# A quantised gated feed-forward layer, unrolled into one-tile periods with three tiles in flight

**Trace summary.** How to read it: one execution, slowest core, us unless ns; L and a number is a source line. 1 busy time by engine, 2 the same in 40 slices (tenths; PEclk the granted TensorE clock), 3 DMA queues, 4 the chain that set the end, 5 groups by cost and what they waited for, 6 DMA issues and landing times. The chain is left out here.

```text
span 2525.8 us, 42467 instructions
## 1 busy us (share of the span) xinstructions
PE 2227.8 (88%) x17133; PEld 1816.4 (72%) x17150; DVE 1386.0 (55%) x2430; ACT 993.1 (39%) x1766; POOL 824.7 (33%) x738
## 2 busy tenths in 40 slices
PE   5988997677769999999999999998499998689995
PEld 4665664333338888999999999997476766679995
DVE  6778875577765344433443344333534443567766
ACT  3776433355543223322322232222344443425652
POOL 3333233232332222222222232222544443125543
PEclk8999998799989999999999999999699999889998
DMA  6553102100011002111111111110100000237765
GB/s 233 163 176 109 47 1 101 51 0 0 0 59 67 34 34 76 67 34 34 67 67 34 34 67 34 34 34 1 49 2 2 2 2 2 97 133 253 281 250 225
DMA packets 45348, 186.77 MB, mean 74 GB/s; under 512 B 6769, under 2 KB 6769, under 8 KB 38897
## 3 DMA queue, kind: packets, MB, share of 16 engines
q1 hardware_dynamic: 38128, 161.16, 17.8%
q0 software_dynamic: 7040, 23.07, 2.6%
HBM read 153.80 MB, written 30.41 MB: 73 GB/s over the span
## 5 line engine op out<-in xcount | busy, mean ns | idle before, releaser
L236 POOL TENSOR_TENSOR c_prob<-c_prob,c_inv_mass 128x512 f32<-128x512 f32 x128 | 130.5, 1040 | 440.4 <-DVE c_inv_mass L228 440.4
L218 ACT ACTIVATE c_prob<-c_s_ps,c_neg_peak 128x256 f32<-128x256 f32 x256 | 117.8, 473 | 363.4 <-DVE c_neg_peak L207 363.4
L47 PE MATMUL c_ring<-c_xt_lo,bc_wq_hi 128*128 128x256 f32 x512 | 151.2, 295 | 5.4 <-POOL c_xt_lo L1582 5.4
L47 PE MATMUL c_ring<-c_ctx_lo,c_w_hi 128*128 128x256 f32 x512 | 145.9, 285 | 0.0
L1181 POOL TENSOR_TENSOR b_hw<-b_h,b_lnw 128x512 f32<-128x512 f32 x64 | 79.9, 1268 | 201.1 <-DVE b_h L1351 201.0
L48 PE MATMUL c_ring<-c_xt_hi,bc_wq_hi 128*128 128x256 f32 x512 | 145.2, 284 | 0.0
L49 PE MATMUL c_ring<-c_xt_hi,bc_wq_lo 128*128 128x256 f32 x512 | 145.1, 283 | 0.0
L48 PE MATMUL c_ring<-c_ctx_hi,c_w_hi 128*128 128x256 f32 x512 | 143.3, 280 | 0.0
L49 PE MATMUL c_ring<-c_ctx_hi,c_w_lo 128*128 128x256 f32 x512 | 143.1, 280 | 0.0
L1586 POOL TENSOR_TENSOR c_ctx_lo<-c_ctx_f,c_ctx_hi 128x1024 fp32r<-128x1024 f32 x32 | 78.2, 2443 | 166.9 <-ACT c_ctx_hi L1736 166.9
L514 POOL TENSOR_TENSOR a_fold<-a_prob 128x1024 f32<-128x1024 f32 x32 | 76.3, 2384 | 157.1 <-ACT a_prob L830 155.3
(11 more groups left out here) (522 smaller groups left out, 7128.5 us busy)
## 6 DMA issues: line engine op xcount, KB each, us to landing
x_res<-b_w SPq DMA_DIRECT2D x48, 512.0 KB, 4.6
e_raw<-e_w SPq DMA_DIRECT2D x16, 1536.0 KB, 7.2
bc_raw<-c_w SPq DMA_DIRECT2D x16, 1024.0 KB, 5.9
c_ctx_f<-ctx_t SPq DMA_DIRECT2D x32, 512.0 KB, 3.3
c_xt_f<-xnt_scratch SPq DMA_DIRECT2D x24, 512.0 KB, 3.3
h_res<-e_w SPq DMA_DIRECT2D x8, 1536.0 KB, 6.9
wq_scratch<-x_res SPq DMA_DIRECT2D x24, 256.0 KB, 2.6
ab_wq<-wq_scratch SPq DMA_DIRECT2D x3, 2048.0 KB, 12.2
```

What stands on the lines that cost most here:

```text
L47: pe.matmul(out, lhs[0], rhs[1], start=first, stop=False)
L218: ins = act.activation(self.prob[:, u % 2, j, 0:w], self.s_ps[:, j, 0:w], ACT.Exp, bias=self.neg_peak[:, u % 2, j:j + 1], scale=self.scale ...
L236: pool.tensor_tensor(part, part, self.inv_mass[:, u % 2, js].unsqueeze(2).to_broadcast([P, 2, w]), ALU.mult).then_inc(self.prob_done, 1)
```

**Starting point.**

- time, median of 3 runs: 2530.22 us (2529.74 to 2530.36)
- the profiled execution's own time: 2527.54 us
- its span in the trace: 2525.8 us
- mean granted TensorE clock: 0.952
- TensorE busy in the span: 2227.8 us (88%)
- VectorE busy: 1386.0 us (55%)
- ScalarE busy: 993.1 us (39%)
- GpSimd busy: 824.7 us (33%)

**Reference program.**

```python
def activation_quant(x):                      # per token, 8 bits
    s = 127 / clip(max(abs(x), axis=-1), 1e-5, None)
    return clip(round(x * s), -128, 127) / s
def weight_quant(w):                          # ternary
    s = 1.0 / clip(mean(abs(w)), 1e-5, None)
    return clip(round(w * s), -1, 1) / s
def bit_linear(x, w):
    return einsum('bsh,oh->bso', activation_quant(x), weight_quant(w))
def _L0_ffn_ref(x, w_gate, w_up, w_down, ln_weight):     # 512 -> 2048 -> 512
    h = silu(bit_linear(x, w_gate)) * bit_linear(x, w_up)
    h = rms_norm(h, ln_weight)
    return bit_linear(h, w_down)
x = x + tanh(g_ffn[0]) * _L0_ffn_ref(_layernorm(x), w_gate, w_up, w_down, ln_weight)
```

**Modification.** The hardware loop over pairs becomes 19 unrolled periods of one tile. In period n TensorE makes the first two quarters of the up part of tile n, turns tile n-2, makes the last two quarters and then the down product of tile n-2. VectorE adds the down product of tile n-3, finds the norm's factor and scales of tile n-1 between the gatings of tile n, and finds the peak of tile n in one reduction over 2048 columns. Each step of the inverse square root takes two operations where it took three. ScalarE copies both halves of the turned tile. GpSimd normalises x, in two operations a tile where VectorE took one. The quantised x has two turned buffers. The preparation of the next layer stands on VectorE in the period behind the last gating. "..." marks removed lines, which stand in the listing above.

```diff
--- before.py
+++ after.py
@@ -1112,9 +1112,15 @@
 
 def quantised_ffn(nc, x_res, ident, begun, handed, ln_row, gate, cross, cross_w):
 
     F = 2048
     FC = F // P
     NB = F // 512
+    PERIODS = TILES + 3
 
     with ExitStack() as ctx:
         def sb(name, shape, dt=F32):
@@ -1124,43 +1130,44 @@
             return nc.alloc_semaphore(f"b_{name}")
 
         w_mean = handed.w_mean
-        gate_sb, gain = sb("gate_sb", [P, 1]), sb("gain", [P, 1])
+        gate_sb, gain, down_gain = sb("gate_sb", [P, 1]), sb("gain", [P, 1]), sb("down_gain", [P, 1])
         lnw = sb("lnw", [P, F])
         ident_b = sb("ident_b", [P, P], BF16)
         norm_of = Norm(nc, "b", x_res, begun, ctx.enter_context, handed.stats)
...
+        xn, xc = sb("xn", [P, TB, D]), sb("xc", [P, TB, D])
+        xq, xqt = sb("xq", [P, TB, D], BF16), sb("xqt", [P, 2, C, TB, P], BF16)
         sg = sb("sg", [P, 2, 512])
-        h = sb("h", [P, 2, F])
-        hw = sb("hw", [P, 2, F])
-        hq = sb("hq", [P, 2, F], BF16)
+        h, hw, hq = sb("h", [P, 2, F]), sb("hw", [P, 2, F]), sb("hq", [P, 2, F], BF16)
         hqt = sb("hqt", [P, FC, P], BF16)
         junk = sb("junk", [P, 512], BF16)
-        h_var, h_tmp = sb("h_var", [P, 1]), sb("h_tmp", [P, 1])
         x_peak, x_scale = sb("x_peak", [P, TB]), sb("x_scale", [P, TB])
-        up_scale, gate_scale = sb("up_scale", [P, TB]), sb("gate_scale", [P, TB])
-        sq_sum, h_peak = sb("sq_sum", [P, 2, NB]), sb("h_peak", [P, 2, NB])
-        sq_all, h_all, h_rstd, h_scale, down_scale = (sb(n, [P, 2]) for n in ("sq_all", "h_all", "h_rstd", "h_scale", "down_scale"))
+        up_scale, gate_scale = sb("up_scale", [P, 2, TB]), sb("gate_scale", [P, 2, TB])
+        sq_sum = sb("sq_sum", [P, 2, NB])
+        h_peak, sq_all, h_var, h_half, h_rstd, h_tmp, h_all, h_scale, down_scale = (
+            sb(n, [P, 2]) for n in ("h_peak", "sq_all", "h_var", "h_half", "h_rstd", "h_tmp", "h_all", "h_scale", "down_scale"))
         g_ps = ctx.enter_context(nc.psum_tensor("b_g_ps", [P, 2, 512], F32))
         u_ps = ctx.enter_context(nc.psum_tensor("b_u_ps", [P, 2, 512], F32))
         xt_ps = ctx.enter_context(nc.psum_tensor("b_xt_ps", [P, C, TB, P], BF16))
         ht_ps = ctx.enter_context(nc.psum_tensor("b_ht_ps", [P, 2, FC // 2, P], BF16))
         d_ps = ctx.enter_context(nc.psum_tensor("b_d_ps", [P, 512], F32))
-        steps, xn_done, spread_x, xq_done, xt_ready, xqt_done = (sem(n) for n in ("steps", "xn_done", "spread_x", "xq_done", "xt_ready", "xqt_done"))
+        gate_in, lnw_in, gain_done, ident_done = sem("gate_in"), sem("lnw_in"), sem("gain_done"), sem("ident_done")
+        cross_in, cross_hi_done, cross_stats = sem("cross_in"), sem("cross_hi_done"), sem("cross_stats")
+        steps, spread_found, centred, xn_done, spread_x, xq_done, xt_ready, xqt_done = (
+            sem(n) for n in ("steps", "spread_found", "centred", "xn_done", "spread_x", "xq_done", "xt_ready", "xqt_done"))
         g_ready, u_ready, sg_done, h_done, hw_done, squared = (sem(n) for n in ("g_ready", "u_ready", "sg_done", "h_done", "hw_done", "squared"))
...
+        spread_h, hq_done, ht_ready, ht_copied, d_ready, x_done, scales_done, down_done = (
+            sem(n) for n in ("spread_h", "hq_done", "ht_ready", "ht_copied", "d_ready", "x_done", "scales_done", "down_done"))
         block = ctx.enter_context(nc.Block())
         wq = [handed.wq[:, 2 * n * C * D:2 * (n + 1) * C * D].bitcast(BF16) for n in range(3)]
         w_gate, w_up = (wq[n].rearrange("p (c n) -> p c n", c=C) for n in (0, 1))
         w_down = wq[2].rearrange("p (k n) -> p k n", k=FC)
-        PAIRS = TILES // 2
+        def tile(n):
+            return 0 <= n < TILES
+        def quarter(k):
+            return slice(k * 512, (k + 1) * 512)
 
         @block.sync
         def _(sp):
@@ -1172,261 +1179,260 @@
 
         @block.gpsimd
         def _(pool):
-            def weight(n, par):
-                if not isinstance(n, int):
+            def weight(n, k):
+                pool.wait_ge(h_done, n * NB + k + 1)
+                if k == 0 and n >= 2:
                     pool.wait_ge(hq_done, n - 1)
...
+                cols = quarter(k)
+                pool.tensor_tensor(hw[:, n % 2, cols], h[:, n % 2, cols], lnw[:, cols], ALU.mult).then_inc(hw_done, 1)
+            def normalise(j):
+                pool.wait_ge(xq_done, j)
+                for t in range(TB):
+                    n = j * TB + t
+                    pool.tensor_tensor(xc[:, t, :], x_res[:, n, :], norm_of.agg[:, n, 0:1].to_broadcast([P, D]), ALU.subtract).then_inc(centred, 1)
+                for t in range(TB):
+                    n = j * TB + t
+                    pool.wait_ge(centred, n - 1)
+                    pool.tensor_tensor(xn[:, t, :], xc[:, t, :], norm_of.rstd[:, n:n + 1].to_broadcast([P, D]), ALU.mult).then_inc(xn_done, 1)
+            pool.wait_ge(spread_found, 1)
+            normalise(1)
             pool.wait_ge(lnw_in, 16)
...
+            for n in range(PERIODS):
+                if tile(n):
+                    for k in range(NB):
+                        weight(n, k)
+                if n % 2 == 1 and tile(n + 3):
+                    normalise((n + 3) // 2)
             pool.wait_ge(cross_hi_done, 1)
             pool.tensor_tensor(cross.wq_lo[:, :, :], cross.raw[:, 0], f32(cross.wq_hi[:, :, :]), ALU.subtract)
 
         @block.tensor
         def _(pe):
-            def turn_x(i):
-                pe.wait_ge(xq_done, i + 1)
-                pe.wait_ge(xqt_done, i)
+            def turn_x(j):
+                pe.wait_ge(xq_done, j + 1)
+                pe.wait_ge(xqt_done, j)
                 for t in range(TB):
                     for c in range(C):
                         mm = pe.transpose(xt_ps[:, c, t, :], xq[:, t, c * P:(c + 1) * P], ident_b[:, :])
                 mm.then_inc(xt_ready, 1)
 
...
+            def up(n, k):
+                if k == 0:
+                    pe.wait_ge(xqt_done, n // 2 + 1)
+                m = n * NB + k
+                for ps, w, free, ready in ((g_ps, w_gate, sg_done, g_ready), (u_ps, w_up, h_done, u_ready)):
+                    if m >= 2:
+                        pe.wait_ge(free, m - 1)
+                    for c in range(C):
+                        mm = pe.matmul(ps[:, k % 2, :], xqt[:, n // 2 % 2, c, n % 2, :], w[:, c, quarter(k)], start=c == 0, stop=c == C - 1)
+                    mm.then_inc(ready, 1)
+            def turn_h(n):
                 pe.wait_ge(hq_done, n + 1)
-                pe.wait_ge(hqt_dve, n)
-                pe.wait_ge(hqt_act, n)
+                pe.wait_ge(ht_copied, 2 * n)
                 for k in range(FC):
-                    mm = pe.transpose(ht_ps[:, k // 8, k % 8, :], hq[:, par, k * P:(k + 1) * P], ident_b[:, :])
+                    mm = pe.transpose(ht_ps[:, k // 8, k % 8, :], hq[:, n % 2, k * P:(k + 1) * P], ident_b[:, :])
                     if k % 8 == 7:
                         mm.then_inc(ht_ready, 1)
+            def down(n):
                 pe.wait_ge(x_done, n)
                 for k in range(FC):
                     if k % 8 == 0:
-                        pe.wait_ge((hqt_dve, hqt_act)[k // 8], n + 1)
+                        pe.wait_ge(ht_copied, 2 * n + k // 8 + 1)
                     mm = pe.matmul(d_ps[:, :], hqt[:, k, :], w_down[:, k, :], start=k == 0, stop=k == FC - 1)
                 mm.then_inc(d_ready, 1)
 
...
+            pe.wait_ge(ident_done, 1)
             turn_x(0)
...
+            for n in range(PERIODS):
+                if tile(n):
+                    up(n, 0)
+                    up(n, 1)
+                if tile(n - 2):
+                    turn_h(n - 2)
+                if n % 2 == 1 and tile(n + 1):
+                    turn_x((n + 1) // 2)
+                if tile(n):
+                    up(n, 2)
+                    up(n, 3)
+                if tile(n - 2):
+                    down(n - 2)
 
         @block.scalar
         def _(act):
-            def round_x(i):
-                act.wait_ge(spread_x, i * TB + TB)
-                act.wait_ge(xt_ready, i)
+            def round_x(j):
+                act.wait_ge(spread_x, j * TB + TB)
+                act.wait_ge(xt_ready, j)
                 act.activation(xq[:, :, :], xn[:, :, :], ACT.Copy, bias=-ROUND).then_inc(xq_done, 1)
 
...
+            def copy_x(j):
+                act.wait_ge(xt_ready, j + 1)
+                if j >= 2:
+                    act.wait_ge(u_ready, 2 * (j - 1) * NB)
+                act.activation(xqt[:, j % 2], xt_ps[:, :, :, :], ACT.Copy).then_inc(xqt_done, 1)
+            def silu(n, k):
+                m = n * NB + k
+                if k == 0:
+                    act.wait_ge(scales_done, n // 2 + 1)
+                act.wait_ge(g_ready, m + 1)
+                if m >= 2:
+                    act.wait_ge(h_done, m - 1)
+                act.activation(sg[:, k % 2, :], g_ps[:, k % 2, :], ACT.Silu, scale=gate_scale[:, n // 2 % 2, n % 2:n % 2 + 1]).then_inc(sg_done, 1)
```

(171 more changed lines are left out.)

84 lines of the change are left out of this document (removed).

**Outcome.** The edit saved 1.7% of the run time.

The changed kernel takes 2486.51 us (median of 4 runs, 2480.72 to 2489.09) beside 2530.08 us before. The ratio is 0.9825, 95% interval 0.9807 to 0.9842: 43.6 us faster. The profiled execution took 2487.09 us, 40.4 us less than that of before.

A forecast was written before the change was run, and what follows sets the result against it. Waits along the chain bound the old 16.0 us tile, with VectorE nearest to a bound; VectorE would set 13.6 us. Sixteen tiles save 38 us, less 4 us charged, leaving 34 us: 2496 us, between 2482 and 2510 us.

The forecast's parts named there:

- The bound before: Tile of the old order, 16.0 us: no engine busy that long, about 4 us of waits from gating to down product.
- The new period: Tile of the changed order: 13.0 us from VectorE plus 0.6 us for ScalarE's fixed order, 13.6 us against 16.0.
- VectorE's busy time a tile: VectorE in the quantised layer: falls from 12.3 us to about 10.5 us a tile by losing copy, normalisation and root operations.
- The wait of the peak for GpSimd's last weighting: VectorE's whole peak starts only after GpSimd's last weighting: a new wait of about 1.5 us a tile.
- The wait for silu behind ScalarE's copies: ScalarE's copies ahead of the third silu hold VectorE in odd periods: 0.6 us a tile added.
- The gaps: Gaps of VectorE's chained small operations, put at about 1 us a tile.
- the PSUM copy of 0.69 us: Copy of the turned tile: VectorE loses 0.69 us a tile, ScalarE gains one copy of 1.01 us.
- 16 tiles at 2.4 us: Whole quantised layer: 13.6 us a tile against 16.0 us, 38 us saved.
- the 4 us charged: End of the layer: next layer's preparation ahead of the last additions to x_res holds the last down product, 4 us lost.
- The way to the other side: VectorE and GpSimd slow each other, queued copy or rounding meets TensorE late: 16.5 us a tile, 2542 us; slower 0.04.

**Why the prediction was right, and where its sum was off.**

**The main cause is the order of the work.** With the one-tile order, while VectorE kept the normalisation of x, the ten-operation root and the PSUM copy, the kernel took 2498.3 us beside 2530.7 us before it: 32.4 of the 45.5 us that the whole change gained beside the same runs. The old order alone, unrolled, gained 1.6 us, within its uncertainty. The old order, unrolled and with normalisation and root lightened for VectorE, gained 11.5 us over the unrolled one. The new order gained 13.0 us from being given these two reliefs and the copy's move. TensorE's clock is not the cause: in two executions of the changed kernel it was granted 0.95 and 0.98 over twelve tiles, and a tile took 13.5 us in both.

The new order as run includes the peak in one reduction, the second turned buffer of x and the new place of the next layer's preparation; none of these was taken back by itself. The peak is a rival in part: one reduction of 2.29 us in place of four of 0.68 us and a small one saves VectorE 0.6 us of work a tile, of the 2.1 us a tile that this kernel gained. Against that, the quarters' peaks hardly waited for GpSimd, 0.2 us over 44 of them, and the one reduction waits 1.95 us in every tile. So it is unlikely to be the source of the gain, but how much it gives or takes is not shown.

**The bound before was read rightly.** The prediction said that no engine was busy for the 16.0 us of a tile and that about 4 us were waits along the chain from gating to the down product. The waits that vanished on ScalarE and TensorE are those: in the same stretch of 170 us silu waited 36.5 us for TensorE before and 2.0 us after, and the down product's wait of 13.2 us for the copy of the turned tile is gone (a single wait of 1.5 us is left in the trace after). On VectorE itself less vanished. Over twelve tiles it was busy 12.2 us a tile and idle 4.0 us before, and busy 10.2 us and idle 3.3 us after. With its three reliefs taken back in the new order it was busy 11.5 us and idle 2.6 us. The order took away 1.4 us of its idling a tile. The reliefs then took 1.3 us of its work away and brought about 0.75 us of the idling back.

**The new period was forecast as 13.6 us, with VectorE setting it; 13.5 us was measured over tiles 1 to 13.** That VectorE's program sets it is shown by giving it work back: with normalisation and root on VectorE again it was busy 0.95 us more a tile, and a tile took 1.07 us longer. The terms were near, and their errors cancelled, which is luck. VectorE's busy time a tile was put at 10.5 us and came to 10.2 us. The wait of the peak for GpSimd's last weighting was put at 1.5 us and measured 1.95 us in every tile. The wait for silu behind ScalarE's copies was put at 0.6 us a tile and came to 0.94 us a tile. The gaps, put at 1 us, were 0.4 us.

**One relief was no relief.** The prediction counted the PSUM copy of 0.69 us as work that VectorE loses. It lost it, but ScalarE then had two copies, 1.92 us, ahead of the third silu, and VectorE waited for that. With norm and root on VectorE in both, the kernel with the copy split between the engines took 14.06 us a tile and the one with both copies on ScalarE 14.57 us. So the copy's move costs about 0.5 us a tile while VectorE has its old norm and root; it was not tried with the light load. Part of the 0.5 us would not come back there: with both copies on ScalarE, VectorE's normalisation of x fell beside a weighting on GpSimd and took 1.01 us a tile (median) in place of 0.71 us, and the changed kernel has no such operation on VectorE.

**The sum came out 10 us short; its largest mis-sized term is the period of a tile.** The prediction counted 16 tiles at 2.4 us and charged 4 us because the next layer's preparation stands ahead of the last additions: 34 us, where 43.6 us was measured. The traces give, between the same events, this account:

| stretch | before us | after us | gained us |
|---|---|---|---|
| first rounding of h, from the start of the span | 478.9 | 486.5 | -7.6 |
| tile 0 to tile 1 | 21.8 | 13.0 | 8.9 |
| tile 1 to tile 13, 12 tiles | 194.4 | 162.0 | 32.4 |
| tile 13 to tile 15 | 35.3 | 20.6 | 14.7 |
| last rounding to last addition | 8.4 | 17.6 | -9.2 |

The 12 tiles gain 2.7 us each against 2.4 us, 3.6 us more than forecast: a tile took 16.2 us before, not 16.0 us, and 13.5 us after, not 13.6 us.

For the ends the forecast amounts to the other 4 tiles at 2.4 us less the 4 us charged, a gain of 5.6 us. The four other rows come to 6.8 us. That they agree is luck, since they are made up otherwise. Of the 7.6 us in the first row, 1.5 us lie ahead of the layer (its first inverse root on VectorE begins at 453.8 us before, 455.3 us after); the first tile's later rounding in the new order is the rest, and the next row gives it back. The drain loses 9.2 us, more than the 4 us charged. With the next layer's preparation moved one period later the drain took 11.3 us, so 6.3 of the 9.2 us are this wait; of the rest, 2 us are the last down product itself, which took 6.5 us at a granted clock of 0.55 where it took 4.5 us at 0.80 before. But the old order had paid for the preparation too: it stood on VectorE between the gatings of tiles 14 and 15, from 707.7 to 713.8 us, and GpSimd's split of the next layer's weights then held one small operation of tile 15's root for 4.3 us. Both are gone from that place, and the last two tiles gain 14.7 us. The prediction counted the loss at the new place and not the gain at the old one. The rows sum to 39.2 us up to the last addition, and 1.3 us come behind it; the medians differ by 43.6 us, since the profiled execution of the kernel before was 2.5 us under its median and that of the changed kernel 0.6 us over its own.

**The way to the other side did not come.** For a slower kernel the prediction needed GpSimd and VectorE to slow each other to 16.5 us a tile. They do meet: of 64 weightings on GpSimd the median took 1272 ns and the longest 2255 ns. The long ones stand beside VectorE's spreading of h, where two weightings took 3.48 us in place of 2.50 us. It happens early in the period, where GpSimd has time to spare; the two weightings ahead of the peak took their usual 2.50 us.

**What to carry to other kernels.**

When no engine is busy for the length of a step and the waits go round from engine to engine, order the engines' programs so that each works on another tile of the chain. The new period is then the longest sum of an engine's load and the waits that its own fixed order makes. That need not be the busiest engine: here VectorE's program set 13.5 us with 10.2 us of work, while TensorE was busy 12.3 us a tile. Look for those waits in the new program before taking work off that engine, as the work that is put ahead of its producer elsewhere can cost as much as it saves. Where a piece of work is moved, take its cost out at the old place as well as adding it at the new one, above all in the fill and the drain, where it stands on the critical path in both.

**What the runs showed of the hardware.**

VectorE and GpSimd held each other for whole instructions. In the changed kernel's drain GpSimd's TENSOR_TENSOR of 128 x 2048 took 4.50 us, and a VectorE TENSOR_TENSOR of 128 x 4 elements issued 0.01 us behind it took 4.51 us; its like takes 0.16 us. In the kernel before the same happened at 722.35 us to an operation of 128 x 1 elements:

```profile
722.13 4.50 POOL L1190 TENSOR_TENSOR bc_wq_lo<-bc_raw,bc_wq_hi 128x2048 fp32r<-128x2048 f32 x1 [1.29 <-ACT bc_wq_hi L1300]
...
722.35 4.30 DVE L82 TENSOR_TENSOR b_h_tmp<-b_h_rstd 128x1 f32<-128x1 f32 x1
726.68 0.16 DVE L84 SCALAR_TENSOR_TENSOR b_h_tmp<-b_h_tmp,b_h_var 128x1 f32<-128x1 f32 x1
```

The other way round, a weighting on GpSimd took up to 2255 ns where its median is 1272 ns, beside VectorE's TENSOR_SCALAR of 1.28 us that spreads h. The Trainium skill, page "SBUF — State Buffer", section "Who interferes with whom", says that a VectorE instruction with two SBUF inputs, or one in a two-port mode, and a GpSimd instruction that reads SBUF exclude each other for the whole instruction. By that rule the traces agree, with 4.51 us for 0.16 us in one direction and about 1 us in the other, the latter if the TENSOR_SCALAR ran in a two-port mode, which the trace does not name. Where the chain of a drain has a small VectorE operation of this kind, a long GpSimd operation that began just ahead of it costs nearly its full length.

TensorE's matmuls of the last down product came 0.41 us apart (6.54 us for 16) after 8.0 us of idling. The granted clock was 0.55 over them, so it stood for the most part at the lower of its two levels, 1.2 GHz. In the twelve tiles of even length the down product took 3.6 to 4.1 us for 16, and the down product just before the last one already took 5.3 us from its start to its end. But the idling does not decide it by itself: in a second execution of the same kernel the last down product took 5.07 us at 0.71 after the same 8.0 us, and with the next layer's preparation moved it took 6.46 us at 0.55 after only 1.7 us. In the kernel before it took 4.47 us at 0.80. What brought the clock down in each stays open.
